# An attention loop of 49 blocks: message sums placed behind the query product, half of the low parts on GpSimd, fences two blocks ahead, both casts in a row

## The chip, the cores and the metric

The kernel runs on one core of one Trainium2 chip. The metric is the device time of one execution in microseconds. Before the change the median of three runs is 4378.67 us (4364.08 to 4378.83).

## The reference, cut to what matters

The program is four layers of a graph network with a layer norm behind each. The change is in the third, the attention layer (n = 6250 nodes, 206250 edges sorted by their end `dst`, 4 heads of 16 features):

```python
hn = (inputs_node @ W_node).reshape(n, H, D)
he = (inputs_edge @ W_edge).reshape(-1, H, DE)
w_q = jnp.einsum('nhd,hd->nh', hn, attn_query)
w_k = jnp.einsum('nhd,hd->nh', hn, attn_key)
w_e = jnp.einsum('ehd,hd->eh', he, attn_edge)
logits = jax.nn.leaky_relu(w_k[src] + w_q[dst] + w_e, negative_slope=0.01)
seg_max = jax.ops.segment_max(logits, dst, num_segments=n)
ex = jnp.exp(logits - seg_max[dst])
denom = jax.ops.segment_sum(ex, dst, num_segments=n)
msg = hn[src] * (ex / denom[dst])[:, :, None]
out = jax.ops.segment_sum(msg, dst, num_segments=n).reshape(n, H * D) + bias + inputs_node
```

The kernel divides by the denominator once a node, after the sums.

## The kernel before

Nodes are held in 49 blocks of 128. The attention stage runs a loop over the blocks n = 0 to 48, and block n owns the edges that end in its nodes, laid out as 50 tiles of 128 edges. Gathers and scatters are products with one-hot matrices in fp8: `rt` (source rows), `dh` and `dT` (destinations, upright and turned). SyncE loads them for each block, 800 KB each, with `wv` (edge terms and ids, 150 KB), in the order rt, wv, dh, dT. `rt` has two buffers, the others three.

For one block the steps are, with their lines:

- `source_rows` (TensorE, L1680): eight groups of at most seven tiles, two products a tile, into a ring of three PSUM banks. `keep_sources` (ScalarE, L1761) copies each group into HK, three buffers of 128 x 50 x 68.
- `turn_ids` (TensorE, L1696) and `keep_ids` (ScalarE, L1779 and L1780) bring the ids into `ext`. From them `fences` (GpSimd, L1812 to L1821) makes step2, wrap and keepn, which mark where a node's edges end.
- `weights` (VectorE, L1838) makes KWT from HK and wv, and `turn_keys` (TensorE, L1689) turns it.
- `segment_max` (VectorE): a scan over keepn and the turned keys (L1847), ends (L1849), four L1851, and VL (L1853). `turn_back` (TensorE, L1702), `max_parts` (VectorE, L1860 and L1861), `spread_max` (TensorE, L1710, 50 products with dh), `node_max` (VectorE, L1867 to L1875, whose last result is QM), `node_to_edge` (TensorE, L1720, 50 products with dT) and `logits` (VectorE, two L1883, then L1885 to L1887) follow on one another.
- For the block before: `exponent` (ScalarE, L1765), `messages` in two halves (VectorE, L1893, in place in HK), `high_part` (ScalarE, L1772: the f16 cast of HK into MB), `low_part` (VectorE, L1898: HK minus its cast, also f16), and `sum_messages` (TensorE, L1728): 50 products of dh with MB, accumulated in one PSUM bank. `take_sums` (VectorE, L1902) reduces that bank into ZD. MB has two buffers.

Every engine works its instructions in the order in which they are written, and semaphores join the engines. So the order is written by hand in one function an engine. TensorE's order in iteration n is: source_rows(n + 1) groups 0 to 3, turn_back(n), sum_messages(n - 2), spread_max(n), turn_ids(n + 1), source_rows(n + 1) groups 4 to 7, node_to_edge(n), turn_keys(n + 1). VectorE's is: segment_max(n), messages(n - 1, 0), max_parts(n), messages(n - 1, 1), take_sums(n - 3), low_part(n - 1, 0), node_max(n), weights(n + 1), low_part(n - 1, 1), logits(n). ScalarE's is: exponent(n - 1), keep_sources(n + 1) groups 0 to 3, high_part(n - 1, 0), keep_ids(n + 1), high_part(n - 1, 1), keep_sources(n + 1) groups 4 to 7. GpSimd runs only fences(n + 1). SyncE's loads of `rt` wait for the source rows of two blocks before (`ring`), those of `dh` for the sum of three blocks before (`weighted`), and stand in one queue.

Of the kernel before, what the change touches and what calls it, by code (L numbers as in the profile page):

```python
# [9 lines left out]
ALU = mybir.AluOpType  # L10
# [11 lines left out]
NB = 49  # L22
# [1011 lines left out]
def gnn_kernel(nc, a, out):  # L1034
# [13 lines left out]
    with ctx:  # L1048
        sems = {}

        def S(name):
            if name not in sems:
                sems[name] = ctx.enter_context(nc.semaphore(name))
            return sems[name]
# [566 lines left out]
        HK = [sb(f"HK{n}", [P, TILES, KW_]) for n in range(3)]  # L1621
# [46 lines left out]
        def pe_attention(pe):  # L1668
            def source_rows(n, groups_):
                if groups_[0] == 0:  # L1670
                    pe.wait_ge(S(f"rt{n % 2}"), 16 * (n // 2 + 1))
                for j in groups_:
                    r = hk_at(n, j)
                    if r >= 3:
                        pe.wait_ge(S("ring_kept"), r - 2)
                    lo, hi = HG[j]
                    for t in range(lo, hi):
                        q = t if t < NB else n
                        for half in range(2):
                            last = pe.matmul(ps[:, r % 3, (t - lo) * KW_:(t - lo + 1) * KW_], rt[n % 2][:, t * P:(t + 1) * P], KN[:, q, half, :],  # L1680
                                             start=half == 0, stop=half == 1)
                    last.then_inc(S("ring"), 1)

            def turn_keys(n):
                pe.wait_ge(S("kw"), n + 1)
                if n >= 1:
                    pe.wait_ge(S("qm"), n)
                for h in range(HEADS):
                    last = pe.transpose(ps[0:TILES, 4, h * P:(h + 1) * P], KWT[n % 2][:, h, :], ident[:, :])  # L1689
                last.then_inc(S("kt"), 1)  # L1690

            def turn_ids(n):
                pe.wait_ge(S(f"wv{n % 3}"), 16 * (n // 3 + 1))
                if n >= 1:
                    pe.wait_ge(S("parts"), n)
                pe.transpose(ps[0:TILES, 5, 0:P], wv[n % 3][:, :, 5], ident[:, :]).then_inc(S("ids"), 1)  # L1696

            def turn_back(n):
                pe.wait_ge(S("lasts"), n + 1)
                pe.wait_ge(S("ids_kept"), n + 1)  # L1700
                for k in range(HEADS):
                    last = pe.transpose(ps[:, 5, P + k * TILES:P + (k + 1) * TILES], VL[0:TILES, k, :], ident[0:TILES, 0:TILES])  # L1702
                last.then_inc(S("bk"), 1)

            def spread_max(n):
                pe.wait_ge(S("parts"), n + 1)
                pe.wait_ge(S(f"dh{n % 3}"), 32 * (n // 3 + 1))
                w = 2 * HEADS + 1
                for t in range(TILES):
                    last = pe.matmul(ps[:, 4, t * w:(t + 1) * w], dh[n % 3][:, t * P:(t + 1) * P], VB[:, t, :], start=True, stop=True)  # L1710
                last.then_inc(S("mx"), 1)

            def node_to_edge(n):
                pe.wait_ge(S("qm"), n + 1)
                if n >= 1:
                    pe.wait_ge(S("logit"), n)
                w = 4 * HEADS
                for bank, (lo, hi) in zip((3, 7), HALVES):
                    for t in range(lo, hi):
                        last = pe.matmul(ps[:, bank, (t - lo) * w:(t - lo + 1) * w], dT[n % 3][:, t * P:(t + 1) * P], QM[:, n, :], start=True, stop=True)  # L1720
                last.then_inc(S("qg"), 1)

            def sum_messages(n):
                pe.wait_ge(S("low_kept"), 2 * n + 2)
                if n >= 1:
                    pe.wait_ge(S("zd"), n)
                for t in range(TILES):
                    last = pe.matmul(ps[:, 6, 0:2 * KW_], dh[n % 3][:, t * P:(t + 1) * P], MB[n % 2][:, t, :, :].rearrange("p a f -> p (a f)"),  # L1728
                                     start=t == 0, stop=t == TILES - 1)
                last.then_inc(S("weighted"), 1)  # L1730

            pe_peak(pe)
            pe.wait_ge(S("table_ready"), 4)
            turn_ids(0)
            source_rows(0, range(8))
            turn_keys(0)
            for n in range(NB):
                if n + 1 < NB:
                    source_rows(n + 1, range(0, 4))
                turn_back(n)  # L1740
                if n >= 2:
                    sum_messages(n - 2)
                spread_max(n)
                if n + 1 < NB:
                    turn_ids(n + 1)
                    source_rows(n + 1, range(4, 8))
                node_to_edge(n)
                if n + 1 < NB:
                    turn_keys(n + 1)
            sum_messages(NB - 2)  # L1750
            sum_messages(NB - 1)

        def act_attention(act):
            def keep_sources(n, groups_):
                for j in groups_:
                    r = hk_at(n, j)
                    lo, hi = HG[j]
                    act.wait_ge(S("ring"), r + 1)
                    if n >= 3:
                        act.wait_ge(S("low_kept"), 2 * (n - 2))  # L1760
                    act.copy(HK[n % 3][:, lo:hi, :], ps[:, r % 3, 0:(hi - lo) * KW_].rearrange("p (t f) -> p t f", f=KW_)).then_inc(S("ring_kept"), 1)  # L1761

            def exponent(n):
                act.wait_ge(S("logit"), n + 1)
                act.activation(HK[n % 3][:, :, D:KW_], LQ[:, :, :], ACT.Exp).then_inc(S("exp"), 1)  # L1765

            def high_part(n, half):
                lo, hi = HALVES[half]
                act.wait_ge(S("msg"), 2 * n + half + 1)
                if n >= 2:  # L1770
                    act.wait_ge(S("weighted"), n - 1)
                act.copy(MB[n % 2][:, lo:hi, 0, :], HK[n % 3][:, lo:hi, :]).then_inc(S("high_kept"), 1)  # L1772

            def keep_ids(n):
                act.wait_ge(S("ids"), n + 1)
                if n >= 2:
                    act.wait_ge(S("lasts"), n - 1)
                    act.wait_ge(S("fences"), n - 1)
                act.copy(ext[n % 2][0:TILES, P + 1:P + 2], ps[0:TILES, 5, 0:1])  # L1779
                act.copy(ext[n % 2][0:TILES, 1:P + 1], ps[0:TILES, 5, 0:P]).then_inc(S("ids_kept"), 1)  # L1780

            keep_ids(0)
            keep_sources(0, range(8))
            for n in range(NB):
                if n > 0:
                    exponent(n - 1)
                if n + 1 < NB:
                    keep_sources(n + 1, range(0, 4))
                if n > 0:
                    high_part(n - 1, 0)  # L1790
                if n + 1 < NB:
                    keep_ids(n + 1)
                if n > 0:
                    high_part(n - 1, 1)
                if n + 1 < NB:
                    keep_sources(n + 1, range(4, 8))
            exponent(NB - 1)
            high_part(NB - 1, 0)
            high_part(NB - 1, 1)

        def pool_attention(g):
            rows_t = slice(0, TILES)

            def fences(n):
# [15 lines left out]
                g.tensor_scalar(wrap[b][rows_t, :], around2[rows_t, :], -BIG, None, ALU.mult)  # L1820
                g.tensor_scalar(keepn[b][rows_t, :, :], step2[b][rows_t, 0:P].unsqueeze(1).to_broadcast([TILES, HEADS, P]), -BIG, None, ALU.mult).then_inc(S("fences"), 1)  # L1821

            g.wait_ge(S("table_ready"), 4)
            fences(0)
            for n in range(NB):
                if n + 1 < NB:
                    fences(n + 1)

        def dve_attention(dve):
            do, tell, TT, TS, STT, CP, over, row = dve_tools(dve)  # L1830
# [89 lines left out]
            for n in range(NB):  # L1920
                segment_max(n)
                if n > 0:
                    messages(n - 1, 0)
                max_parts(n)
                if n > 0:
                    messages(n - 1, 1)
                if n > 2:
                    take_sums(n - 3)
                if n > 0:
                    low_part(n - 1, 0)  # L1930
                node_max(n)
                if n + 1 < NB:
                    weights(n + 1)
                if n > 0:
                    low_part(n - 1, 1)
                logits(n)
            for half in range(2):
                messages(NB - 1, half)
            for half in range(2):
                low_part(NB - 1, half)  # L1940
            for n in range(NB - 3, NB):
                take_sums(n)
            dve.wait_ge(S("zd"), NB)
            den = ZD[:, :, D:KW_]
# [560 lines left out]
```

## Time and profile before

| | |
|---|---|
| median of three runs | 4378.67 us |
| the profiled execution | 4378.83 us, span 4377.0 us |
| VectorE, TensorE, ScalarE, GpSimd busy over the span | 71%, 61%, 41%, 45% |
| attention loop, first scan to last sum | about 2804 to 3915 us of the span |
| in it: VectorE, TensorE, ScalarE, GpSimd busy | 827, 692, 363, 201 of 1111 us |

The span runs from the first to the last instruction. Busy time doesn't count waits. The loop is a quarter of the span; what lies ahead of it (edge passes) and behind it (two passes over the adjacency) isn't touched by the change. The granted clock of TensorE, a share of 2.4 GHz, is 0.69 over the loop.

### The profile page before, as it was taken

Reading aid. Unit: us, or ns where it says so; the run is one execution under the profiler, and the core shown is the slowest. Engines: PE = TensorE matmul, PEld = TensorE weight load, DVE = VectorE, ACT = ScalarE, POOL = GpSimd, SP = SyncE. Lnnn points to the kernel's source line nnn. Section 1 sums busy time; section 2 is a strip of 40 time slices with the busy share of each in tenths; the row PEclk is TensorE's granted clock in tenths of the full one; section 3 lists DMA queues with packets and bytes.
Section 4 is the critical chain, followed back from the end, with each engine's and each line's share of the span. In section 5 each row is a group of like instructions: output and inputs, shape, how many; then the busy total and the mean of one; then the engine's idle time right before and its main releaser. Section 6 shows DMA issues by size and latency. Waiting matters only on the chain.

```text
span 4377.0 us, 80939 instructions
## 1 busy us (share of the span) xinstructions
PE 2661.3 (61%) x31311; PEld 2160.5 (49%) x31311; DVE 3094.8 (71%) x5877; ACT 1779.5 (41%) x3279; POOL 1973.2 (45%) x2034
## 2 busy tenths in 40 slices
PE   3555555555555555555556789666666666647693
PEld 2444444454454554444445445555565556534352
DVE  5888888888888887888876312677777777772405
ACT  1466556666566665666655000233333333320000
POOL 4777777777777777777771000111111111100000
PEclk9788888888788888888877899767667677668896
DMA  6565565654656656566445266233332333315551
GB/s 166 172 216 198 177 227 189 225 205 176 225 193 223 207 175 227 186 225 210 143 162 194 117 251 263 84 119 121 121 117 105 117 121 121 120 72 231 210 218 61
DMA packets 224920, 753.81 MB, mean 172 GB/s; under 512 B 68653, under 2 KB 82797, under 8 KB 218264
## 3 DMA queue, kind: packets, MB, share of 16 engines
q1 hardware_dynamic: 171736, 690.67, 43.0%
q0 software_dynamic: 52800, 57.90, 4.4%
q8 instruction: 257, 4.21, 0.4%
q14 instruction: 127, 1.04, 0.1%
HBM read 433.12 MB, written 315.25 MB: 171 GB/s over the span
## 4 chain that ended last, share of the span: by engine, by line
POOL 38%; PE 23%; DVE 19%; issue 14%; ACT 2%; DMA 1%; SPq 1%; POOLq 0%; ACTq 0%; DVEq 0%
POOL cells L2120 38%; PE ps L1394 12%; PE ps L1728 6%; DVE HK L1893 4%; DVE MB L1898 2%; ACT HK L1761 2%; PE ps L1710 1%; DVE SC L1847 1%; DVE SC L1851 1%; SPq L1981 1%; DVE QE L1883 1%; PE ps L1407 1%; PE ps L1286 1%; DMA RB<-cells 1%; DVE LQ L1885 1%
## 5 line engine op out<-in xcount | busy, mean ns | idle before, releaser
L2120 POOL DMA_INDIRECT cells<-rows,idx x1628 | 1764.8, 1084 | 551.7 <-issue 495.0
L2172 PE MATMUL ps<-hot,r_hot 128*128 128x256 fp8e4 x2450 | 445.7, 312 | 965.0 <-DVE hot L2399 938.8
L2275 ACT ACTIVATE TA<-ps 128x1024 fp8e4<-128x1024 f32 (+1 forms) x637 | 634.0, 995 | 847.6 <-PE ps L2172 825.2
L2172 PEld LDWEIGHTS ps<-hot,r_hot 128*128 128x128 fp8e4 x2450 | 212.5, 106 | 1110.4 <-DVE hot L2399 1076.5
L1812 POOL TENSOR_TENSOR step<-ext 50x129 f32<-50x129 f32 x49 | 20.6, 421 | 1338.3 <-ACT ext L1780 1338.3
L2398 DVE TENSOR_TENSOR r_hot<-iota_p,RB 128x512 fp8e4<-128x512 f32 (+1 forms) x637 | 423.0, 664 | 233.8 <-DMA RB<-cells 230.4
L1394 PE MATMUL ps<-AR,T 128*128 128x512 fp8e4 (+1 forms) x2744 | 532.5, 356 | 34.8 <-DVEq L1252 34.8
L2399 DVE TENSOR_TENSOR hot<-iota_p,RB 128x512 fp8e4<-128x512 f32 (+1 forms) x637 | 421.8, 662 | 0.0
L1394 PEld LDWEIGHTS ps<-AR,T 128*128 128x128 f16 x2744 | 270.8, 99 | 287.7 <-DVEq L1252 36.0
L1728 PE MATMUL ps<-MB,dh 128*128 128x136 f16 x2450 | 254.8, 296 | 188.1 <-DVE ZD L1902 188.1
L1680 PE MATMUL ps<-KN,rt 128*128 128x68 f16 x4900 | 247.5, 223 | 188.6 <-DMA rt<-r_turned 129.8
L2281 ACT CAST TD<-ps 128x512 fp8e4<-128x512 f32 (+1 forms) x637 | 361.5, 568 | 0.0
L1728 PEld LDWEIGHTS ps<-MB,dh 128*128 128x128 fp8e4 x2450 | 245.9, 136 | 193.8 <-issue 182.9
L1680 PEld LDWEIGHTS ps<-KN,rt 128*128 128x128 fp8e4 x4900 | 233.9, 118 | 210.7 <-DMA rt<-r_turned 144.9
L2411 DVE SCALAR_TENSOR_TENSOR Y<-mt,Y 128x256 f16<-128x256 f32 (+1 forms) x637 | 262.4, 412 | 83.2 <-ACT Y L2294 82.6
L2406 DVE SCALAR_TENSOR_TENSOR mt<-RB,scale_s,ps 128x256 f32<-128x256 f32 (+1 forms) x637 | 294.4, 462 | 0.0
L2154 PE MATMUL ps<-WE,xT 128*128 128x136 f32 (+1 forms) x1628 | 282.5, 312 | 12.2 <-ACT rows L2260 8.7
L2207 PE MATMUL ps<-Y,hot 128*128 128x129 f16 x2450 | 277.3, 240 | 0.7 <-DVE Y L2411 0.7
L2197 PE MATMUL ps<-G,TA 128*128 128x64 f16 x4900 | 276.4, 203 | 0.2 <-ACT TA L2275 0.2
L2197 PEld LDWEIGHTS ps<-G,TA 128*128 128x128 fp8e4 x4900 | 260.6, 106 | 30.8 <-ACT TA L2275 0.3
L2294 ACT ACTIVATE Y<-mt 128x256 f16<-128x256 f32 (+1 forms) x637 | 273.6, 430 | 0.4 <-DVE mt L2406 0.4
L2183 PE MATMUL ps<-hot 128*128 128x128 fp8e4 x2450 | 269.9, 238 | 0.0
(268 smaller groups left out, 4548.3 us busy)
## 6 DMA issues: line engine op xcount, KB each, us to landing
AR<-adj SPq DMA_DIRECT2D x196, 800.0 KB, 9.8
cells<-empty SPq DMA_DIRECT2D x49, 1750.0 KB
RB<-cells SPq DMA_DIRECT2D x49, 1750.0 KB, 7.7
xe<-edge_attr SPq DMA_DIRECT2D x73, 704.0 KB
d_hots<-hot SPq DMA_DIRECT2D x49, 800.0 KB
r_turned<-TA SPq DMA_DIRECT2D x49, 800.0 KB
adj<-TA SPq DMA_DIRECT2D x49, 800.0 KB
d_turned<-TD SPq DMA_DIRECT2D x49, 800.0 KB
```

The costliest lines, as they stand in the source:

```text
L1394: pe.matmul(ps[:, b0 + h, 0:(m1 - m0) * P].rearrange("p (m n) -> p m n", n=P), T2[:, t, :], AR[:, s0 + m0:s0 + m1, t * P:(t + 1) * P], sta ...
L1680: last = pe.matmul(ps[:, r % 3, (t - lo) * KW_:(t - lo + 1) * KW_], rt[n % 2][:, t * P:(t + 1) * P], KN[:, q, half, :], start=half == 0, s ...
L1728: last = pe.matmul(ps[:, 6, 0:2 * KW_], dh[n % 3][:, t * P:(t + 1) * P], MB[n % 2][:, t, :, :].rearrange("p a f -> p (a f)"), start=t == 0 ...
L2120: g.indirect_dma_start(out=cells, out_offset=bass.IndirectOffsetOnAxis(ap=idx[c % 4][0:m, u:u + 1], axis=0), in_=rows[c % 4][0:m, u, :], i ...
L2154: last = pe.matmul(ps[0:n, 1, v * 136:(v + 1) * 136], xT[:, k, 0:n], WE[:, :], start=True, stop=True)
L2172: last = pe.matmul(ps_ta[:, k, :, :], r_hot[g % 3][:, k, :], ident_and(i % 2, t), start=True, stop=t < NB)
L2197: last = pe.matmul(ps_gat[g % 2][:, k, :], TA[:, i % 2, 0, t * P:(t + 1) * P], G[:, q, half, :], start=half == 0, stop=half == 1)
L2275: act.activation(TA[:, i % 2, :, t0 * P:(t0 + n) * P].rearrange("p k (t n) -> p t k n", n=P), ps_ta[:, 0:n, :, :], ACT.Copy, scale=ONE8, s ...
L2281: act.copy(TD[:, i % 2, t0 * P:(t0 + n) * P], ps_dt[:, 0:n * P], saturate=False).then_inc(S("dt_kept"), 1)
L2398: TT(r_hot[g % 3][:, 0:n, :], at, RB[i % 2][:, t0:t0 + n, D + HEADS].unsqueeze(2).to_broadcast([P, n, P]), ALU.is_equal, saturate=False)
L2399: TT(d_hot[i % 2][:, t0:t0 + n, :], at, RB[i % 2][:, t0:t0 + n, D + HEADS + 1].unsqueeze(2).to_broadcast([P, n, P]), ALU.is_equal, saturat ...
L2406: STT(mt[g % 3][:, 0:n, :], RB[i % 2][:, t0:t0 + n, 0:D], scale_s[:, 0:1], ps_gat[g % 2][:, 0:n, :], ALU.mult, ALU.add).then_inc(S("mixed" ...
```

## The change

- `sum_messages` goes to the end of TensorE's iteration and handles block n - 1, no longer n - 2. `take_sums` takes block n - 2.
- `turn_back` goes ahead of the first source groups.
- The second half of the low part goes from VectorE to GpSimd, with a semaphore of its own, `low_pool`; what waited for both halves now waits for `low_kept` and `low_pool`.
- `turn_ids`, `keep_ids` and `fences` run two blocks ahead, at the end of TensorE's and ScalarE's iterations. On GpSimd the low part stands ahead of the fences.
- ScalarE makes the two casts in a row, and the ids are kept behind the last source groups.

```diff
             def turn_ids(n):
                 pe.wait_ge(S(f"wv{n % 3}"), 16 * (n // 3 + 1))
                 if n >= 1:
-                    pe.wait_ge(S("parts"), n)
+                    pe.wait_ge(S("ids_kept"), n)
+                if n >= 2:
+                    pe.wait_ge(S("parts"), n - 1)
...
             def turn_back(n):
                 pe.wait_ge(S("lasts"), n + 1)
-                pe.wait_ge(S("ids_kept"), n + 1)
+                pe.wait_ge(S("ids_kept"), min(n + 2, NB))
...
             def sum_messages(n):
-                pe.wait_ge(S("low_kept"), 2 * n + 2)
+                pe.wait_ge(S("low_kept"), n + 1)
+                pe.wait_ge(S("low_pool"), n + 1)
...
             turn_ids(0)
+            turn_ids(1)
             source_rows(0, range(8))
             turn_keys(0)
             for n in range(NB):
+                turn_back(n)
                 if n + 1 < NB:
                     source_rows(n + 1, range(0, 4))
-                turn_back(n)
-                if n >= 2:
-                    sum_messages(n - 2)
                 spread_max(n)
                 if n + 1 < NB:
-                    turn_ids(n + 1)
                     source_rows(n + 1, range(4, 8))
                 node_to_edge(n)
                 if n + 1 < NB:
                     turn_keys(n + 1)
-            sum_messages(NB - 2)
+                if n + 2 < NB:
+                    turn_ids(n + 2)
+                if n >= 1:
+                    sum_messages(n - 1)
             sum_messages(NB - 1)
...
                     if n >= 3:
-                        act.wait_ge(S("low_kept"), 2 * (n - 2))
+                        act.wait_ge(S("low_kept"), n - 2)
+                        act.wait_ge(S("low_pool"), n - 2)
...
             keep_ids(0)
+            keep_ids(1)
             keep_sources(0, range(8))
...
                 if n > 0:
                     high_part(n - 1, 0)
-                if n + 1 < NB:
-                    keep_ids(n + 1)
-                if n > 0:
                     high_part(n - 1, 1)
                 if n + 1 < NB:
                     keep_sources(n + 1, range(4, 8))
+                if n + 2 < NB:
+                    keep_ids(n + 2)
...
+            def low_part(n, half):
+                lo, hi = HALVES[half]
+                g.wait_ge(S("high_kept"), 2 * n + half + 1)
+                g.tensor_tensor(MB[n % 2][:, lo:hi, 1, :], HK[n % 3][:, lo:hi, :], MB[n % 2][:, lo:hi, 0, :], ALU.subtract).then_inc(S("low_pool"), 1)
+
             g.wait_ge(S("table_ready"), 4)
             fences(0)
+            fences(1)
             for n in range(NB):
-                if n + 1 < NB:
-                    fences(n + 1)
+                if n > 0:
+                    low_part(n - 1, 1)
+                if n + 2 < NB:
+                    fences(n + 2)
+            low_part(NB - 1, 1)
...
                     messages(n - 1, 1)
-                if n > 2:
-                    take_sums(n - 3)
+                if n > 1:
+                    take_sums(n - 2)
                 if n > 0:
                     low_part(n - 1, 0)
                 node_max(n)
                 if n + 1 < NB:
                     weights(n + 1)
-                if n > 0:
-                    low_part(n - 1, 1)
                 logits(n)
             for half in range(2):
                 messages(NB - 1, half)
-            for half in range(2):
-                low_part(NB - 1, half)
-            for n in range(NB - 3, NB):
+            low_part(NB - 1, 0)
+            for n in range(NB - 2, NB):
                 take_sums(n)
```

## Rows read from the trace of the kernel before

**Rows 1.** Lines of three periods: count, busy us and mean ns, idle before and releaser.

```profile
L1838 DVE SCALAR_TENSOR_TENSOR KWT<-HK,scale_s,wv 128x200 f32<-128x200 f32 x3 | 2.7, 916 | 1.7 <-ACT HK L1761 1.7
...
L1867 DVE TENSOR_SCALAR c<-ps 128x50 f32<-128x50 f32 x3 | 0.6, 210 | 14.5 <-PE ps L1710 14.5
```

**Rows 2.** Timeline, VectorE, scans 2, 4, 49: start, us, engine, line, [idle before].

```profile
2817.58 1.21 DVE L1847 TENSOR_TENSOR_SCAN SC<-keepn,ps 50x512 f32<-50x512 f32 x1
...
2852.74 1.20 DVE L1847 TENSOR_TENSOR_SCAN SC<-keepn,ps 50x512 f32<-50x512 f32 x1
...
3877.09 1.21 DVE L1847 TENSOR_TENSOR_SCAN SC<-keepn,ps 50x512 f32<-50x512 f32 x1
```

**Rows 3.** Timeline of VectorE over one block, 3285.5 to 3309.2 us.

```profile
3285.61 1.21 DVE L1847 TENSOR_TENSOR_SCAN SC<-keepn,ps 50x512 f32<-50x512 f32 x1
...
3288.22 0.68 DVE L1853 SCALAR_TENSOR_TENSOR VL<-step,SC 50x512 f32<-50x512 f32 x1
...
3293.18 1.92 DVE L1898 TENSOR_TENSOR MB<-HK,MB 128x1700 f16<-128x1700 f32 x1
3300.53 0.21 DVE L1867 TENSOR_SCALAR c<-ps 128x50 f32<-128x50 f32 x1 [5.43 <-PE ps L1710]
...
3301.26 0.45 DVE L1869 TENSOR_TENSOR ms<-ms,c 128x200 f32<-128x200 f32 x1
...
3303.29 0.16 DVE L1875 SCALAR_TENSOR_TENSOR QM<-m,QM 128x4 f16<-128x4 f32 x1
...
3306.61 1.03 DVE L1883 TENSOR_REDUCE QE<-ps 128x200 f32<-128x400 f32 x2
```

**Rows 4.** Timeline of TensorE over the same block, and the stage's last sum.

```profile
3286.11 3.19 PE L1680 MATMUL ps<-KN,rt 128*128 128x68 f16 x56 [3.85 <-DMA rt<-r_turned]
3289.24 0.45 PE L1702 MATMUL ps<-ident,VL 50*128 50x50 f32 x4
3293.41 5.83 PE L1728 MATMUL ps<-MB,dh 128*128 128x136 f16 x50 [3.73 <-DVE ZD L1902]
...
3300.49 1.31 PE L1680 MATMUL ps<-KN,rt 128*128 128x68 f16 x36
...
3303.51 1.41 PE L1720 MATMUL ps<-QM,dT 128*128 128x16 f16 x50
...
3911.73 3.12 PE L1728 MATMUL ps<-MB,dh 128*128 128x136 f16 x50 [0.48 <-DVE ZD L1902]
```

**Rows 5.** Timeline of ScalarE in the same block: one cast, four copies.

```profile
3290.67 1.61 ACT L1772 CAST MB<-HK 128x1700 f16<-128x1700 f32 x1 [0.77 <-DVE HK L1893]
...
3302.41 1.56 ACT L1761 COPY HK<-ps 128x476 f32<-128x476 f32 x4
```

**Rows 6.** Lines of GpSimd over the whole span: count, busy us, mean ns.

```profile
L1821 POOL TENSOR_SCALAR keepn<-step 50x512 f32<-50x512 f32 x49 | 72.7, 1483 | 3.1
...
L1817 POOL TENSOR_TENSOR around<-around 50x128 f32<-50x128 f32 x49 | 19.2, 392 | 0.0
...
L1814 POOL COPY first_id<-ext 50x1 f32<-50x1 f32 x49 | 8.9, 181 | 0.0
```

**Rows 7.** Timeline of VectorE and GpSimd where operations of both meet.

```profile
2824.94 1.92 DVE L1898 TENSOR_TENSOR MB<-HK,MB 128x1700 f16<-128x1700 f32 x1
2825.56 1.56 POOL L1812 TENSOR_TENSOR step<-ext 50x129 f32<-50x129 f32 x1 [9.96 <-ACT ext L1780]
...
2829.20 0.56 DVE L1838 SCALAR_TENSOR_TENSOR KWT<-HK,scale_s,wv 128x200 f32<-128x200 f32 x1
...
2829.55 1.48 POOL L1821 TENSOR_SCALAR keepn<-step 50x512 f32<-50x512 f32 x1
2829.60 2.34 DVE L1898 TENSOR_TENSOR MB<-HK,MB 128x1700 f16<-128x1700 f32 x1
...
3302.64 0.39 POOL L1817 TENSOR_TENSOR around<-around 50x128 f32<-50x128 f32 x1
...
3302.73 0.32 DVE L1873 SCALAR_TENSOR_TENSOR m<-m 128x4 f32<-128x4 f32 x1
```

## The prediction

> **What bounds the kernel now.** I read the windows and the lines first, then one block of the attention stage engine by engine. The change touches only the attention loop, which runs 49 blocks of one pattern. From the fourth scan to the last, 45 periods take 3877.09 - 2852.74 = 1024.35 us, 22.76 us each [rows 2]. No engine is full in a period. VectorE carries the longest chain, and in it the reader is to see two idle stretches and one long operation. The lines of three periods put 14.5 us of idle time ahead of L1867, 4.84 us a block, ended by TensorE, and 1.7 us ahead of L1838, 0.56 us a block, ended by ScalarE [rows 1]. The block shows why L1867 waits. VectorE has closed its first low part at 3295.10, but `spread_max` (L1710) stands on TensorE's queue behind `sum_messages` (L1728), which started only at 3293.41, after `take_sums` had emptied its bank [rows 3, 4]. That sum took 5.83 us here, 117 ns a product, the rate of TensorE's lower clock of 1.2 GHz; at the end of the stage, behind a long burst, 50 products took 3.12 us, the rate of 2.4 GHz [rows 4]. So each block pays for a sum that `node_max` doesn't need.
>
> **What is taken away.** Moving the sum behind `node_to_edge` removes the 4.84 us: TensorE's own work between the end of VL and `node_max` becomes the turn back, 56 source products and 50 of `spread_max`, and VectorE needs 9.5 us from its scan to the end of the first low part (3285.61 to 3295.10) [rows 3]. At the fast rate this is 0.5 us (L1702), 56 products at the 36 ns of L1680's row at 3300.49, 2.0 us, and 1.4 us for 50 narrow ones as L1720 has them [rows 4], done 7.2 us after the scan. The second low part leaves VectorE. With it goes the whole stretch from the end of `node_max` (L1875, 3303.45) to the start of `logits` (L1883, 3306.61), 3.16 us: the wait of 0.56 us, `weights`, the low part [rows 3]; what stands there instead is the first term below. What is left of a period is 22.76 - 4.84 - 3.16 = 14.8 us. The wait of the first source rows for their load (3.85 us [rows 4]) goes as well, since the sum that frees `dh` is one block younger and SyncE's queue, in which the next `rt` and `wv` stand behind `dh` and `dT`, moves forward by most of a block. I give it no credit of its own: today the sum waits behind it anyway. The second wait of `turn_ids` and of `turn_back` is met a block ahead and costs nothing.
>
> **What comes in its place.** Terms to be added to the 14.8 us.
>
> First, `node_to_edge` lies bare. Its 50 products start 0.06 us after QM is complete (3303.45) and last 1.41 us [rows 3, 4]. Until now the wait, `weights` and the second low part covered them. Afterwards only `weights` does, which is shorter than they are, so `logits` starts 1.55 us behind `node_max` at the fast clock. But TensorE will have been idle for about 5 us before, apart from 8 products, and the row at 3286.11 has 56 source products in 3.19 us, 57 ns each, after 3.85 us of idle time [rows 4]. I expect that rate: 50 x 56 ns = 2.8 us, and so **2.9 us**; the ends are 1.55 us and, at 60 ns, 3.1 us.
>
> Second, ScalarE. The casts are now queued behind the four copies of the source rows, and these start later, since `turn_back` goes ahead of them on TensorE. VL (L1853) is complete 3.3 us after the scan starts [rows 3], the turn back ends at 3.8, the copies run from 4.4 and take 1.56 us for four with two narrow ones, about 2.0 for four wide ones, to 6.35; the first cast (1.61 us [rows 5]) ends at 7.96 and the second at 9.6. The first low part started 7.57 us after the scan [rows 3], and will start at about 7.95: **0.35 us**. With source rows at the slow rate it would be 1.6 us.
>
> Third, and the largest unknown: the second low part on GpSimd. No row has a GpSimd operation of 1700 elements a partition. The lower end is the slope of tensor_tensor: (392 - 181) ns over some 128 elements is 1.65 ns each, so 2.8 + 0.2 = 3.0 us. The upper end is the whole 392 ns over 129 elements, 3.04 ns, 5.2 us; keepn, one input and 512 elements, has 2.9 ns and lies close to it [rows 6]. I take **3.7 us**, nearer to the lower end, because that is the same operation with its fixed cost taken out. It is not free for VectorE. At 2825.56 a GpSimd tensor_tensor took 1.56 us in place of 0.39: VectorE's L1898, with two inputs in SBUF, was running until 2826.86, and GpSimd ended 0.26 us later. The other way round L1873 took 0.32 us where L1875, of its size, took 0.16, and ended 0.02 us behind GpSimd's L1817 [rows 3, 6, 7]. So of two such operations the one that comes later waits for the other. The second cast ends while VectorE is in its first low part (to 9.9 us). GpSimd then gets in at its end and holds VectorE's next operation with two SBUF inputs, L1869, which would have started 3301.26 - 3300.53 = 0.73 us later. The operation is 3.7 - 0.14 us from there, so VectorE stands for 3.56 - 0.73 = **2.8 us**, and everything behind it stands too: the rest of `node_max`, `weights`, `logits`, and on TensorE `node_to_edge`, the keys, the ids and the sum. The ends are 2.1 us (3.0) and 4.3 us (5.2); and less, if the hold is shorter than the operation (rival A).
>
> The fences run after the low part and after `keep_ids`, which now ends each iteration of ScalarE, so they fall beside `logits` and the next segment maximum. Their collisions with VectorE change places. Those in `node_max` I leave in the 14.8 us; that in L1838, 0.92 us in place of the 0.56 us at 2829.20 [rows 1, 7], was in the stretch taken out, so **0.36 us** is added back. None (0) and twice as much are the ends. The sum itself starts when the ids are turned, some 19.7 us after the scan, at a rate between the two, ends by about 23.6, and the next `turn_back` can't start before 24.5. So it is hidden, with 0.9 us to spare.
>
> **The Trainium skill** has a rule against the change. A row first: L1898 at 2829.60 lost only 0.42 us (2.34 in place of 1.92) to keepn, which started 0.05 us before it and ran for another 1.06 us [rows 7]. By "SBUF — State Buffer", section "Who interferes with whom", VectorE with two SBUF inputs and a GpSimd instruction that reads SBUF exclude each other for the whole instruction. The tensor_tensor rows agree with it, keepn's doesn't. By the rule the third term is the full one, and the period is the one below; by keepn's row it is rival A's.
>
> **The sum.** 14.8 + 2.9 + 0.35 + 2.8 + 0.36 = 21.2 us a period in place of 22.76: 1.6 us by 45 is 71 us. The two periods before the fourth scan, 2852.74 - 2817.58 = 35.2 us [rows 2], had no such TensorE wait and become 42.4, 7 us more. At the end one sum less lies bare, 3.1 to 5.8 us by its rows, but GpSimd's last low part is 1.8 us longer than VectorE's: 2 us less. Together 67 us less than the profiled execution's 4378.83 us (1.8 us of it outside the span; the median of the three is 4378.67, so it needs no correction): 4312, said as **4310 us**. The ends of the terms: GpSimd at 3.0 us gives 4280, at 5.2 us gives 4379; `node_to_edge` at the fast rate gives 4250, and with both favourable ends 4220.
>
> **The rivals.**
> **A, the hold is short.** If GpSimd's operation holds VectorE as keepn did, about 0.4 us of its time, L1869 isn't late at all and the third term goes: 18.4 us a period, 2.8 x 47 = 132 us less, 4180; with the short idle stretch that TensorE then has, `node_to_edge` may stay fast, 17.0 us and 4120. For it: L1898 beside keepn. Against it: L1812, L1873, which are the same operation. Chance 0.2.
> **B, TensorE takes over.** If the source rows run slow (3.2 us in place of 2.0) and the sum takes 5.8 us, the sum ends 1 us after VL, the copies on ScalarE, the casts and the first low part follow late: about 23.0 us a period, 4395. For it: the sums of 5.83 us. Against: from `node_to_edge` to the source rows TensorE now works with hardly a gap. Chance 0.1.
> **C, slower.** GpSimd takes longer than the 5.2 us, because its f32 and f16 operands or the 68-element rows cost it more than the fences' rows show. L1869 waits for all of it. From 5.1 us the gain is gone, from 5.6 us the kernel is slower by over 0.5%, and at 7 us the price is 3.3 x 47 = 155 us: 4467. For it: nothing of this size has run there. Against: both slopes are under it. Chance 0.1.
> **The change does nothing** isn't a separate case: the 4.84 us goes in any of them.
>
> **How the numbers follow.** The forecast has 0.6, A 0.2, B 0.1, C 0.1. Its own range is 4220 to 4379. The range for 8 in 10 reaches into A and to B: 4150 to 4395. Faster by over 0.5% (22 us, about what a measurement of this kernel can tell from no change) is A and all of the forecast but GpSimd above 4.7 us, together 0.70. Within 0.5% are the rest of the forecast and most of B, 0.15. Slower has C and a part of B, 0.15.
>
> **What would show it.** The scans 21.2 us apart. No idle time ahead of L1867, at most 0.4 us ahead of L1898, and a stretched L1869, of about 3 us, whose end follows GpSimd's. If GpSimd's subtract takes 3.7 us and L1869 stays at 0.4, it is A. `logits` 1.55 or 2.9 us behind `node_max` tells the clock of `node_to_edge`. The 50 products of L1728 under 4.5 us and no wait of L1702 for them tell against B. The forecast would be wrong from the ground if a load (`wv` for `turn_ids`, now ahead of the sum) were late in each block.

## The result, and the profile after

The changed kernel takes 4207.01 us (median of four, 4199.28 to 4215.7), the kernel before 4373.35 us in the same comparison. The ratio is 0.9622, 95% interval 0.959 to 0.9655: 166 us less. The forecast was 67 us less. The sign was right, but the gain is two and a half times the one forecast. The time lies in the range for 8 in 10 (4150 to 4395) and outside the forecast's own (4220 to 4379): the part in which it lies was put there for rival A, whose mechanism didn't happen.

The page of the kernel after, its head and the group that is new on GpSimd:

```profile
span 4197.5 us, 80940 instructions
## 1 busy us (share of the span) xinstructions
PE 2568.5 (61%) x31311; PEld 2070.2 (49%) x31311; DVE 3115.6 (74%) x5828; ACT 1769.1 (42%) x3279; POOL 2150.7 (51%) x2083
...
L1831 POOL TENSOR_TENSOR MB<-HK,MB 128x1700 f16<-128x1700 f32 x49 | 178.8, 3650 | 326.6 <-ACT MB L1777 326.6
```

The same line of the kernel before:

```profile
PE 2661.3 (61%) x31311; PEld 2160.5 (49%) x31311; DVE 3094.8 (71%) x5877; ACT 1779.5 (41%) x3279; POOL 1973.2 (45%) x2034
```

VectorE does 49 large subtracts less and is busy for 21 us more. The reader is to see in this that a busy time can hold a wait: it is in L1883 below.

The timeline of the kernel after, the scans 2, 4 and 49 that answer to [rows 2] (start us, us, engine, line):

```profile
2805.75 1.20 DVE L1861 TENSOR_TENSOR_SCAN SC<-keepn,ps 50x512 f32<-50x512 f32 x1
...
2845.17 1.20 DVE L1861 TENSOR_TENSOR_SCAN SC<-keepn,ps 50x512 f32<-50x512 f32 x1
...
3703.38 1.21 DVE L1861 TENSOR_TENSOR_SCAN SC<-keepn,ps 50x512 f32<-50x512 f32 x1
```

45 periods take 858.2 us, 19.07 us each in place of 22.76: 166 us, as much as the whole difference of the two medians. The pattern of three unlike periods is gone; 19.06 to 19.09 stand in a row, up to a last one of 18.92. The stretch from the second scan to the fourth is 39.4 us in place of 35.2.

The timeline of VectorE, TensorE and GpSimd in one block of the kernel after, whose scan starts at 3264.81; it answers to [rows 3, 4]. L1912 is the low part on VectorE, L1831 that on GpSimd, L1881 to L1889 are `node_max`, L1852 is `weights`, L1722 `node_to_edge`, L1897 the start of `logits`:

```profile
3273.01 1.93 DVE L1912 TENSOR_TENSOR MB<-HK,MB 128x1700 f16<-128x1700 f32 x1 [0.19 <-ACT MB L1777]
3274.57 3.66 POOL L1831 TENSOR_TENSOR MB<-HK,MB 128x1700 f16<-128x1700 f32 x1 [6.37 <-ACT MB L1777]
...
3274.85 0.20 DVE L1881 TENSOR_SCALAR c<-ps 128x50 f32<-128x50 f32 x1
3274.97 0.57 DVE L1882 TENSOR_REDUCE ms<-ps 128x200 f32<-128x400 f32 x1
...
3275.57 2.88 DVE L1883 TENSOR_TENSOR ms<-ms,c 128x200 f32<-128x200 f32 x1
...
3279.62 0.16 DVE L1889 SCALAR_TENSOR_TENSOR QM<-m,QM 128x4 f16<-128x4 f32 x1
3279.74 0.57 DVE L1852 SCALAR_TENSOR_TENSOR KWT<-HK,scale_s,wv 128x200 f32<-128x200 f32 x1
...
3279.84 1.50 PE L1722 MATMUL ps<-QM,dT 128*128 128x16 f16 x50 [4.15 <-DVE QM L1889]
...
3281.38 1.06 DVE L1897 TENSOR_REDUCE QE<-ps 128x200 f32<-128x400 f32 x2 [1.07 <-PE ps L1722]
```

L1881 starts with no idle time behind L1912. GpSimd takes 3.66 us. L1883, 0.45 us before [rows 3], takes 2.88 us and ends 0.2 us behind it. And `logits` starts 1.60 us behind the end of L1889 (3279.78), with `node_to_edge` in 1.50 us after 4.15 us of idle time.

The granted clock of that stretch in the kernel after, a share of 2.4 GHz (windows: stretch, its us, busy us and count of each engine, PEclk, DMA share, GB/s):

```profile
3279.84:3281.30 1.46, 1.46 (x51) 1.46 (x52) 0.46 (x1) 0.00 (x0) 0.00 (x0) 0.50 0.00 0
```

So TensorE had fallen to 1.2 GHz, as I expected, and the 50 products took 1.50 us all the same. Here the prediction failed: it had 2.8 us for them.

### The profile page after: what moved, and what is told of

Read it like the earlier page. It is cut to its first block, busy times and chain, and to the rows that moved or that the text cites. A ratio compares the mean times of both kernels' runs of the same rounds, so it can differ in the third digit from the quotient of the medians.

```text
span 4197.5 us, 80940 instructions
## 1 busy us (share of the span) xinstructions
PE 2568.5 (61%) x31311; PEld 2070.2 (49%) x31311; DVE 3115.6 (74%) x5828; ACT 1769.1 (42%) x3279; POOL 2150.7 (51%) x2083
## 4 chain that ended last, share of the span: by engine, by line
POOL 36%; DVE 23%; PE 20%; issue 13%; ACT 4%; DMA 3%; SPq 1%; POOLq 0%; ACTq 0%; DVEq 0%
POOL cells L2131 36%; PE ps L1394 13%; DVE ms L1883 3%; DVE MB L1912 2%; ACT MB L1777 2%; PE ps L1722 2%; DVE SC L1865 2%; DMA RB<-cells 2%; DVE SC L1861 1%; SPq L1992 1%; DVE QE L1897 1%; ACT HK L1766 1%; PE ps L1407 1%; PE ps L1680 1%; DVE VL L1867 1%
## 5 line engine op out<-in xcount | busy, mean ns | idle before, releaser
L1831 POOL TENSOR_TENSOR MB<-HK,MB 128x1700 f16<-128x1700 f32 x49 | 178.8, 3650 | 326.6 <-ACT MB L1777 326.6
L1423 ACT COPY OT<-ps 128x896 f32<-128x896 f32 x28 | 25.4, 906 | 599.4 <-PE ps L1397 599.4
L1766 ACT COPY HK<-ps 128x476 f32<-128x476 f32 (+1 forms) x392 | 177.1, 537 | 214.0 <-PE ps L1680 213.6
L2165 PEld LDWEIGHTS ps<-WE,xT 128*128 128x128 f32 (+1 forms) x1628 | 237.9, 212 | 18.0 <-issue 15.6
```

Source lines behind the costliest of these rows:

```text
L2165: last = pe.matmul(ps[0:n, 1, v * 136:(v + 1) * 136], xT[:, k, 0:n], WE[:, :], start=True, stop=True)
```

## The experiments

Eight kernels. Periods are the distance from the fourth scan to the last, over 45, as above.

| kernel | time, us | period, us |
|---|---|---|
| before | 4368 to 4373 | 22.76 |
| after | 4207 | 19.07 |
| after, low parts all on VectorE | 4116 | 17.09 |
| before, second low part on GpSimd | 4419 | 23.90 |
| after, GpSimd reads one tensor | 4220 | 18.98 |
| after, 50 wider products | 4385 | 22.65 |
| before, only the sum moved | 4104 | 17.04 |
| after, 6 tiles on GpSimd | 4094 | 16.79 |
| after, 12 tiles on GpSimd | 4125 | 17.39 |
| after, GpSimd only writes | 4081 | 16.56 |

Those of 4220, 4385, 4125 and 4081 us are single executions. Times outside the loop differ by some 20 us from one trace to another (the first scan stands at 2804.55 before, at 2790.69 after, and at 2812.36 in the kernel whose GpSimd reads one tensor), so for small differences the period is the better reading.

**The new order with the low parts on VectorE.** Both halves on VectorE, the second between `weights` and `logits`, with `low_pool` now set by VectorE. What stands behind the loop follows and is left out here.

```diff
-                if n > 0:
-                    low_part(n - 1, 1)
                 if n + 2 < NB:
                     fences(n + 2)
...
-                TT(MB[n % 2][:, lo:hi, 1, :], HK[n % 3][:, lo:hi, :], MB[n % 2][:, lo:hi, 0, :], ALU.subtract).then_inc(S("low_kept"), 1)
+                TT(MB[n % 2][:, lo:hi, 1, :], HK[n % 3][:, lo:hi, :], MB[n % 2][:, lo:hi, 0, :], ALU.subtract).then_inc(S(("low_kept", "low_pool")[half]), 1)
...
                 if n + 1 < NB:
                     weights(n + 1)
+                if n > 0:
+                    low_part(n - 1, 1)
                 logits(n)
...
```

> The changed kernel with its second low part back on VectorE, between weights and logits; the new order, the fences two blocks ahead and the casts in a row stay. Theory 1 (the new order brings the gain, the GpSimd part costs more than it saves): L1883, at 2.87 us in the changed kernel, returns to 0.4 (2.5 us less); the low part's 1.9 us lies for 1.1 us in the wait for node_to_edge and costs 0.8. Period 19.07 - 2.5 + 0.8 = 17.4 us, time about 4207 - 1.7 x 47 = 4128. Theory 2 (taking the low part off VectorE is worth its 1.84 us, and L1883 waits for something other than GpSimd): L1883 stays long, period 20 to 21 us, about 4260 to 4300.

Measured: 4116.21 us, ratio to before 0.942 (0.9403 to 0.9436), period 17.09. The same block position in the timeline of this kernel (VectorE and TensorE; L1878 to L1886 are `node_max`, L1894 is the start of `logits`):

```profile
3208.35 0.37 DVE L1880 TENSOR_TENSOR ms<-ms,c 128x200 f32<-128x200 f32 x1
...
3210.00 0.57 DVE L1849 SCALAR_TENSOR_TENSOR KWT<-HK,scale_s,wv 128x200 f32<-128x200 f32 x1
3210.10 1.50 PE L1722 MATMUL ps<-QM,dT 128*128 128x16 f16 x50 [1.91 <-DVE QM L1886]
3210.41 1.92 DVE L1909 TENSOR_TENSOR MB<-HK,MB 128x1700 f16<-128x1700 f32 x1
...
3212.24 1.04 DVE L1894 TENSOR_REDUCE QE<-ps 128x200 f32<-128x400 f32 x2
```

L1880 is back at 0.37 us. The low part fills the time in which VectorE would wait for `node_to_edge` and runs on for some 0.6 us. Theory 1 holds: the GpSimd part of the change costs 1.98 us a period, 91 us in all, and the rest of the change brings 251 us.

**The GpSimd part alone.** The kernel before, with the second low part behind the fences on GpSimd, and with the waits that belong to it (left out here).

```diff
                 if n + 1 < NB:
                     fences(n + 1)
+                if n > 0:
+                    low_part(n - 1, 1)
...
-                if n > 0:
-                    low_part(n - 1, 1)
                 logits(n)
```

> The kernel before with nothing changed but the second low part, which GpSimd does behind its fences of the same iteration. Theory 1 (GpSimd's operation with two SBUF inputs holds VectorE's): the fences end at about 4.9 us after node_max starts, the subtract of 3.65 us then holds L1885 (LQ); logits ends 1.2 us later than before in spite of 1.9 us less work. Period 22.76 + 1.2 = 24.0 us, time about 4373 + 56 = 4429. Theory 2 (no hold, the offload is a plain gain): logits starts 1.55 us behind node_max in place of 3.16, period 21.2 us, about 4300.

Measured: 4419.08 us, ratio 1.0113 (1.0095 to 1.0131), period 23.90, as theory 1 had it. Timeline of VectorE and GpSimd:

```profile
3355.02 1.06 DVE L1893 TENSOR_REDUCE QE<-ps 128x200 f32<-128x400 f32 x2
3356.11 3.25 DVE L1895 SCALAR_TENSOR_TENSOR LQ<-QE,scale_s,KWT 128x200 f32<-128x200 f32 x1
```

```profile
3355.58 3.42 POOL L1828 TENSOR_TENSOR MB<-HK,MB 128x1700 f16<-128x1700 f32 x1
```

Here it is another instruction, the first in `logits` with two SBUF inputs, that stands until GpSimd's end (0.56 us before, 3.25 now). L1893, which reads PSUM, runs beside GpSimd at its old length. So the hold is no matter of L1869's own data. It goes with GpSimd to whatever two-input operation comes next. On the old order the part costs about 50 us, 1.14 us a period.

**What GpSimd reads.** Two kernels: the subtract replaced by a tensor_scalar that reads HK alone, and by a fill. Both leave that half of the low parts out of the sums.

```diff
-                g.tensor_tensor(MB[n % 2][:, lo:hi, 1, :], HK[n % 3][:, lo:hi, :], MB[n % 2][:, lo:hi, 0, :], ALU.subtract).then_inc(S("low_pool"), 1)
+                g.tensor_scalar(MB[n % 2][:, lo:hi, 1, :], HK[n % 3][:, lo:hi, :], 0.0, None, ALU.mult).then_inc(S("low_pool"), 1)
```

> The changed kernel in which GpSimd's operation reads one SBUF tensor (HK times 0, a tensor_scalar of the same 128 x 1700) in place of two; that half of the low parts is zero, so the sums lose it. Theory 1 (GpSimd holds VectorE for its whole operation whatever it reads): the operation takes 4.2 us by keepn's slope, L1883 3.4 us or so, period 19.6 us. Theory 2 (a one-input operation holds only for its first 0.4 us, as keepn did): L1883 0.4 us, period 19.07 - 2.5 = 16.6 us, about 4090, whatever the operation's length.

```diff
-                g.tensor_tensor(MB[n % 2][:, lo:hi, 1, :], HK[n % 3][:, lo:hi, :], MB[n % 2][:, lo:hi, 0, :], ALU.subtract).then_inc(S("low_pool"), 1)
+                g.memset(MB[n % 2][:, lo:hi, 1, :], 0.0).then_inc(S("low_pool"), 1)
```

> The changed kernel in which GpSimd's operation reads nothing: a fill with zero of the same 128 x 1700 f16, so that half of the low parts is left out of the sums. Theory 1 (it is reading SBUF that holds VectorE's second input): L1883 at 0.37 us, period 19.07 - 2.5 = 16.6 us, about 4090. Theory 2 (any access of GpSimd to SBUF holds it): L1883 stretched by about the fill's length less 0.87 us.

GpSimd's group in the lines of the kernel with one input, and L1883 there (duration min/median/max, first and last start):

```profile
L1831 POOL TENSOR_SCALAR MB<-HK 128x1700 f16<-128x1700 f32 x49 | 231.3, 4720 | 324.4 <-ACT MB L1777 324.4
```

```profile
L1883 DVE TENSOR_TENSOR ms<-ms,c x40: 2783/2786/2789, 2858.8 to 3599.1; 128x200 f32<-128x200 f32 x40
```

The two in one block, on the timeline of this kernel:

```profile
3275.37 4.73 POOL L1831 TENSOR_SCALAR MB<-HK 128x1700 f16<-128x1700 f32 x1 [6.36 <-ACT MB L1777]
3276.38 2.79 DVE L1883 TENSOR_TENSOR ms<-ms,c 128x200 f32<-128x200 f32 x1
```

The same group and L1883 of the kernel with the fill:

```profile
L1831 POOL MEMSET MB<- 128x1700 f16 x49 | 74.3, 1516 | 324.7 <-ACT MB L1777 324.7
```

```profile
L1883 DVE TENSOR_TENSOR ms<-ms,c x45: 366/367/370, 2855.7 to 3584.5; 128x200 f32<-128x200 f32 x45
```

The fill holds nothing: L1883 0.367 us, period 16.56, as theory 1 had it. In the block that starts at 3176.18 the fill stands from 3185.91 to 3187.43, under the end of the low part and over the whole of L1883 (3186.94 to 3187.31), and neither is longer for it. With one input neither theory is right. L1883 ends 0.9 us ahead of GpSimd (3279.17 and 3280.10): when the low part ended, GpSimd had 4.4 us left to go, and it held VectorE for some 3.1 of them. So this one-input operation holds VectorE for a large part of its length, not for the first 0.4 us as keepn did. Why it lets go before its end, and why keepn did so early (it reads 128 elements four times over), isn't settled.

**The length of the hold.** The low part of the last 6, then of the last 12 tiles on GpSimd; VectorE does 25 tiles where it does now, and the other 19 or 13 between `weights` and `logits`. The diff is that for 6; the waits for `low_kept` count both of VectorE's parts again and are left out here.

```diff
-                lo, hi = HALVES[half]
+                lo, hi = 44, 50
                 g.wait_ge(S("high_kept"), 2 * n + half + 1)
...
-                lo, hi = HALVES[half]
+                lo, hi = ((0, 25), (25, 44))[half]
                 dve.wait_ge(S("high_kept"), 2 * n + half + 1)
...
                     weights(n + 1)
+                if n > 0:
+                    low_part(n - 1, 1)
                 logits(n)
...
```

> The changed kernel with 6 of the 50 tiles of the low part on GpSimd, 25 on VectorE as now and 19 on VectorE between weights and logits. By GpSimd's 3.65 us for 25 tiles, 6 tiles take 1.0 us, of which 0.87 us lie beside L1867 and L1868, which read PSUM: L1869 is held by 0.2 us. VectorE's 19 tiles take 1.4 us, 0.43 us less than 25. Theory 1 (hold as long as the operation, gap of 1.07 us for node_to_edge): period 17.08 - 0.43 + 0.2 = 16.85 us, 4105, the fastest. Theory 2 (each GpSimd operation brings a fixed hold beyond its length): no faster than the order alone, 17.1 us or more.

> As the split with 6, but 12 tiles on GpSimd and 13 on VectorE between weights and logits, where they fit the wait for node_to_edge. Theory 1 (the hold is the operation's length): GpSimd 1.85 us, L1869 about 1.2 us long (0.37 + 0.85), period 19.07 - 1.7 = 17.3 us. Theory 2 (the hold doesn't follow the length): L1869 stays above 2 us, period 18 us or more.

GpSimd's group and L1883, with 6 tiles:

```profile
L1831 POOL TENSOR_TENSOR MB<-HK,MB 128x408 f16<-128x408 f32 x49 | 58.2, 1187 | 327.7 <-ACT MB L1777 327.7
```

```profile
L1883 DVE TENSOR_TENSOR ms<-ms,c x45: 405/411/416, 2850.9 to 3589.7; 128x200 f32<-128x200 f32 x45
```

and with 12:

```profile
L1831 POOL TENSOR_TENSOR MB<-HK,MB 128x816 f16<-128x816 f32 x49 | 96.4, 1967 | 326.8 <-ACT MB L1777 326.8
```

```profile
L1883 DVE TENSOR_TENSOR ms<-ms,c x43: 1186/1191/1196, 2858.6 to 3589.0; 128x200 f32<-128x200 f32 x43
```

From 6 to 12 and 25 tiles GpSimd goes 1.19, 1.97, 3.65 us and L1883 0.41, 1.19, 2.87: each step the same to 0.01 us. For the subtract, the hold is the length of GpSimd's operation, less what lies beside operations that read PSUM. The forecasts of both were close (16.85 and 17.3 us). The measured time with 6 tiles is 4094.02 us, ratio 0.9358 (0.9332 to 0.9383), period 16.79: the fastest complete kernel here, with the reservation that its interval overlaps that of the kernel with only the sum moved, below.

**The price of `node_to_edge` by the clock.** 50 more products ahead of it, of the same dT tiles, with 64 columns in place of 16; nobody reads them.

```diff
                 w = 4 * HEADS
+                for t in range(TILES):
+                    pe.matmul(ps[:, 5, 384:448], dT[n % 3][:, t * P:(t + 1) * P], KN[:, n, 0, 0:64], start=True, stop=True)
                 for bank, (lo, hi) in zip((3, 7), HALVES):
```

> The changed kernel with 50 more products ahead of node_to_edge, of the same dT tiles with 64 columns, written to a free part of a bank that nobody reads. Theory 1 (TensorE is at 1.2 GHz there, and products of 16 columns take 30 ns at either clock, as something other than the columns bounds them): the 64-column products take 53 to 57 ns each, 2.8 us, the 16-column ones behind them still 28 to 30 ns, period 19.07 + 2.8 = 21.9 us. Theory 2 (the clock had not fallen): 30 to 36 ns each, 1.8 us, period 20.9.

Timeline of TensorE in this kernel, and the granted clock of the two stretches:

```profile
3334.93 2.85 PE L1721 MATMUL ps<-KN,dT 128*128 128x64 f16 x50 [4.41 <-DVE QM L1891]
3337.59 1.51 PE L1724 MATMUL ps<-QM,dT 128*128 128x16 f16 x50
```

```profile
3334.93:3337.55 2.62, 2.62 (x50) 2.62 (x51) 0.46 (x1) 0.00 (x0) 0.00 (x0) 0.50 0.00 0
3337.70:3338.90 1.20, 1.20 (x50) 1.20 (x48) 0.00 (x0) 0.00 (x0) 0.00 (x0) 0.50 0.00 0
```

At one clock, 1.2 GHz, and with the same weights to load, 64 columns take 57 ns and 16 columns 30 ns a product. At 2.4 GHz, 16 columns take 28 ns and 68 columns 36 ns [rows 4], and 9 columns 28 ns. The row of the last, from the timeline of the kernel before, and the granted clock of its stretch and of the two of [rows 4]:

```profile
3252.83 1.41 PE L1710 MATMUL ps<-VB,dh 128*128 128x9 bf16 x50
```

```profile
3252.83:3254.20 1.37, 1.37 (x54) 1.37 (x52) 0.00 (x0) 0.00 (x0) 0.00 (x0) 1.00 0.32 51
3303.51:3304.90 1.39, 1.39 (x50) 1.31 (x50) 0.89 (x2) 0.46 (x2) 1.33 (x2) 1.00 0.99 410
3300.50:3301.80 1.30, 1.30 (x37) 1.17 (x35) 1.20 (x4) 1.11 (x3) 0.71 (x2) 1.00 0.79 276
```

So products of 16 columns, each with weights of its own to load, take 28 to 30 ns at either clock, and 9 columns are no faster at the full one; the wider ones here take longer, and at the lower clock more so. What sets the 28 to 30 ns isn't shown. Theory 1 holds for the products. Its period was short, 22.65 against 21.9 us: in two of three blocks the first source rows then take about 3.1 us, in the third 2.5 (1.96 in the changed kernel), and VectorE's low part waits 0.7 to 1.6 us for its cast. That is a part of rival B's chain, seen at work.

**Only the sum moved.** The kernel before with one edit.

```diff
                 turn_back(n)
-                if n >= 2:
-                    sum_messages(n - 2)
                 spread_max(n)
...
                     turn_keys(n + 1)
-            sum_messages(NB - 2)
+                if n >= 1:
+                    sum_messages(n - 1)
             sum_messages(NB - 1)
...
-                if n > 2:
-                    take_sums(n - 3)
+                if n > 1:
+                    take_sums(n - 2)
...
```

> The kernel before with one edit: the message sum moves behind turn_keys and takes block n - 1, take_sums block n - 2. No GpSimd part, fences one ahead, turn_back behind the first source groups, the ids between the casts. Theory 1 (the place of the sum is the whole gain; the other parts of the order are worth about nothing): the 4.84 us ahead of L1867 and the 0.56 us ahead of L1838 go, period 17.3 us, against 17.08 with all of the new order, time about 4125. Theory 2 (turn_back must come first, or the sum delays source rows, turn_back and casts): the source rows start behind the sum, L1898 waits for its cast, and L1867 keeps a wait of 1 to 2 us; period 18.5 to 19.5 us, 4180 to 4230.

Measured: 4103.63 us, ratio 0.9374 (0.9345 to 0.9403), period 17.04. Theory 1 holds. The timeline of TensorE in one block, whose scan starts at 3184.81 (L1728 is the sum of the iteration before, cut by the view's start, L1702 `turn_back`, L1710 `spread_max`):

```profile
3183.70 4.06 PE L1728 MATMUL ps<-MB,dh 128*128 128x136 f16 x40
3187.60 1.95 PE L1680 MATMUL ps<-KN,rt 128*128 128x68 f16 x56
3189.47 0.45 PE L1702 MATMUL ps<-ident,VL 50*128 50x50 f32 x4
3190.82 1.42 PE L1710 MATMUL ps<-VB,dh 128*128 128x9 bf16 x50 [0.90 <-DVE VB L1860]
```

`turn_back` comes 1.4 us behind VL here, and VectorE loses 0.2 us by it, as it has the first messages to make meanwhile. The one edit brings 268 us. Turning back first, the fences two blocks ahead and the casts in a row bring nothing beyond it that these runs can tell: 17.09 against 17.04 us. Whether they help once GpSimd has its part wasn't run.

## Why the prediction was wrong in size

**Right, by its own steps.** The 4.84 us ahead of L1867 went, with no idle time left there, and so did the wait of the first source rows for their load. GpSimd's row has 3.65 us, forecast 3.7. That it is so close is in part luck: the 3.7 was picked between 3.0 and 5.2, and some 0.2 of the 3.65 is waiting for VectorE's low part, as the same subtract took 3.42 us where it had none. GpSimd came in at the end of VectorE's first low part, and L1883 waited for it. The wait of the low part for its cast was 0.19 us and its start 0.28 us late beyond the fences' part (3273.01 - 3264.81 = 8.20 us behind the scan, 7.57 before, less 0.35 in L1865), forecast 0.35. `wv` was never late, and the sum was hidden.

**The step that failed** is the first term, "I expect that rate: 50 x 56 ns = 2.8 us, and so 2.9 us". It took the 57 ns of a source product, which has 68 columns, for one of 16. The clock was as low as expected; the products don't follow it. `logits` starts 1.60 us behind `node_max`, so the term was 1.3 us too large, 58 of the 99 us that the forecast lacks. For the same reason the sign that the prediction named for the clock, 1.55 or 2.9 us, can't tell it: 1.60 us came at the lower one. The trace of before has the right price. Here are the same 50 products behind 2.52 us of idle time (timeline of TensorE, last block), and the windows row of that stretch with the granted clock:

```profile
3894.06 1.50 PE L1720 MATMUL ps<-QM,dT 128*128 128x16 f16 x50 [2.52 <-DVE QM L1875]
```

```profile
3894.06:3895.50 1.44, 1.44 (x50) 1.41 (x50) 1.44 (x1) 0.00 (x0) 0.00 (x0) 0.50 0.00 0
```

**Three smaller terms,** all in one direction. The hold was 2.87 - 0.37 = 2.5 us, and 0.08 us of it was already in the 14.8 us, as L1869 had 0.45: 2.4 in place of 2.8. GpSimd ended 3.3 us behind the low part's end (3274.94 to 3278.23), where I had 3.56, and L1883 needed 0.2 us of its 0.37 after that. The fences' collisions were kept at full size in `node_max` and 0.36 us were added for L1838; in fact they are in L1865 (1.48 us in place of 1.13) and two operations of `logits` (0.46 and 0.41 in place of 0.37), 0.48 us in all, as much as those in `node_max` before. So the 0.36 was too much. The cast's wait was 0.1 us less. 1.3 + 0.4 + 0.36 + 0.1 = 2.2 us, and 21.2 - 2.2 = 19.0, the measured 19.07. Over 45 periods the 2.1 us are 95 of the 99 us that the forecast lacks. The rest is at the ends of the loop: from the last scan to the end of the last sum it is 5.6 us less, not 2, and the start costs 6 us more, not 7 (4.3 in the two periods of the forecast, and 2.0 in the one before them, which it left out).

**The rivals.** A, the short hold, would have given 4120 to 4180 and is refuted by L1883 and by the rows with 6, 12 and 25 tiles; that the result lies nearer to it than to the forecast is chance. B didn't happen: source rows and `turn_back` run at the fast rate. A part of its chain is seen when TensorE gets 2.85 us more a block. C needed an operation of over 5 us. C had the wait right and its size wrong: with what it saves on VectorE, the GpSimd part costs 91 us here, out of a gain of 251.

**The rule of the Trainium skill** ("SBUF — State Buffer", "Who interferes with whom") is that VectorE with two SBUF inputs and a GpSimd instruction that reads SBUF exclude each other for the whole instruction, and that one that only writes doesn't contend. The subtracts here agree with it, to 0.01 us a step, and so does the fill, which holds nothing. The one-input operation doesn't quite: L1883 ended 0.9 us ahead of it, and there the measurement decides.

I also stopped one question short. The prediction priced the change as a whole and didn't ask what its order would bring with the low part left where it was. Its own terms say so: the stretch for `node_to_edge` and the hold came to 5.7 us there, where the low part on VectorE would have covered most of the first and avoided the second.

## What to carry to other kernels

Price the parts of a combined change one by one, also those that the change ties together: here one moved sum brings 268 us, and the part that seemed to relieve the fullest engine gives back 91. In these runs a subtract moved from VectorE to GpSimd was free only beside VectorE's idle time and operations that read at most one tensor from SBUF; size the piece to that stretch (6 tiles of 50 here). Before a slower TensorE clock is put into a sum, look for products of the same width at that clock: those of 16 columns don't follow it here.

## What the runs showed of the hardware

- Products of 16 columns take 30 ns each at a granted clock of 0.5 and 28 ns at the full one; products of 64 columns 57 ns at 0.5, those of 68 columns 57 ns at 0.54 and 36 ns at the full one.
- A GpSimd subtract of f32 and f16 took 1.19, 1.97, 3.65 us for 408, 816, 1700 elements a partition, 1.9 ns for each element more; these include some 0.2 us of waiting for VectorE's low part, without which the longest took 3.42 us (the GpSimd part alone). A tensor_scalar with one input took 4.72 us for 1700, longer than the subtract with two.
- A one-input GpSimd operation of 4.72 us held VectorE's two-input operation until some 3.1 us behind the end of the low part; a fill didn't hold it.
- The scan, with one input in SBUF and one in PSUM, took 1.20 us at 3264.81 in the kernel after beside two GpSimd tensor_tensor (3265.01 and 3265.37, 0.39 us each), and 1.21 us at 3285.61 in the kernel before [rows 3], where GpSimd was idle.
